# A bias that is copied into its PSUM bank by ScalarE instead of being added by two products with ones

## The diff under test

At the start TensorE puts the two bias rows into the bank once and ScalarE copies the bank to a tile `bias_rows` in SBUF. From the second duo on, ScalarE copies `bias_rows` into the bank in each step, right after it has copied the transposed x1, and the z1 products add to what is there. TensorE waits for that copy (`prefilled`) in place of `back_ready`. The start flag of the `dx` products now stands on the first product of the bank alone.

```diff
--- before.py
+++ after.py
@@ -163,6 +163,7 @@
         bias_h = sb("bias_h", [33, 2, D], F32R)
         bias_l = sb("bias_l", [33, 2, D], F32R)
         bias = sb("bias", [128, 2, D], F32R)
+        bias_rows = sb("bias_rows", [TOK, 2, D])
         rate_bias = sb("rate_bias", [TOK, 1])
         half_rate = sb("half_rate", [TOK, 1])
         table_in = sb("table_in", [TOK, 2])
@@ -254,6 +255,9 @@
         u_ready = sem("u_ready")
         x1t_filled = sem("x1t_filled")
         x1t_ready = sem("x1t_ready")
+        rows_filled = sem("rows_filled")
+        rows_ready = sem("rows_ready")
+        prefilled = sem("prefilled")
         z1_filled = sem("z1_filled")
         t1_ready = sem("t1_ready")
         s1_ready = sem("s1_ready")
@@ -569,6 +573,14 @@
                         if s.has(1):
                             act.wait_ge(z1_filled, s.n(1))
                         nc.scalar.copy(x1_t[:, :, 0:TOK], four(p_tr)[:, :, 0:TOK]).then_inc(x1t_ready, 1)
+                        if s.has(1):
+                            act.wait_ge(rows_ready, 1)
+                            act.wait_ge(t1_ready, s.n(1))
+                            act.wait_ge(back_ready, s.n(1))
+                            nc.scalar.copy(zd, bias_rows[:, :, :]).then_inc(prefilled, 1)
+                        else:
+                            act.wait_ge(rows_filled, 1)
+                            nc.scalar.copy(bias_rows[:, :, :], zd).then_inc(rows_ready, 1)
                     if s.has(-1):
                         act.wait_ge(xt_filled, s.n(-1))
                         if s.has(1):
@@ -810,8 +822,12 @@
                                       skip_group_check=True)
                     return last
 
-                def biased(dst, l):
-                    return mm(dst, bias_on[:, :], bias[:, l, :], start=False, stop=True, skip_group_check=True)
+                def biased(dst, l, start=False):
+                    return mm(dst, bias_on[:, :], bias[:, l, :], start=start, stop=True, skip_group_check=True)
+
+                for v in range(2):
+                    last = biased(zd[:, v, :], 1, v == 0)
+                last.then_inc(rows_filled, 1)
 
                 def step(s):
                     if s.has(0):
@@ -842,7 +858,8 @@
                         for v in range(2):
                             for k in range(KT):
                                 last = mm(zd[:, v, :], dz1_t[:, 2 * k + v, 0:TOK], w1_t[:, k, :],
-                                          start=(k == 0), stop=(k == KT - 1), skip_group_check=True)
+                                          start=(v == 0 and k == 0), stop=(k == KT - 1),
+                                          skip_group_check=True)
                         last.then_inc(dx_filled, 1)
                     if s.has(0):
                         pe.wait_ge(x1_ready, s.n(0))
@@ -859,12 +876,13 @@
                     if s.has(0):
                         pe.wait_ge(x1t_ready, s.n(0))
                         if s.has(1):
-                            pe.wait_ge(back_ready, s.n(1))
+                            pe.wait_ge(prefilled, s.n(1))
+                        else:
+                            pe.wait_ge(rows_ready, 1)
                         for v in range(2):
                             for k in range(KT):
-                                mm(zd[:, v, :], x1_t[:, 2 * k + v, 0:TOK], raw_w[:, 1, k, :],
-                                   start=(k == 0), stop=False, skip_group_check=True)
-                            last = biased(zd[:, v, :], 1)
+                                last = mm(zd[:, v, :], x1_t[:, 2 * k + v, 0:TOK], raw_w[:, 1, k, :],
+                                          start=False, stop=(k == KT - 1), skip_group_check=True)
                         last.then_inc(z1_filled, 1)
                     if s.has(1):
                         pe.wait_ge(dz0_ready, s.n(1))
```

## The program it belongs to

```python
def _lmm(Ws, bs, x):
    for i in range(L):                      # L = 2
        x = x + jax.nn.silu(x @ Ws[i] + bs[i])
    return x
...
keys = x @ Wk
queries = x @ Wq
values = x @ Wv
alr = (jax.nn.sigmoid(x @ Wlr + blr) * MAX_ALR).reshape(-1)

def loss_fn(params):
    Ws_, bs_ = params
    preds = _lmm(Ws_, bs_, keys).reshape(-1, D)
    tgt = values.reshape(-1, D)
    per_tok = jnp.mean((preds - tgt) ** 2, axis=-1)
    return jnp.sum(per_tok * alr)
gWs, gbs = jax.grad(loss_fn)((Ws, bs))
```

## Baseline

| what | value |
|---|---|
| time, median of 3 runs | 2616.32 us (2615.56 to 2616.78) |
| the profiled execution's own time | 2615.61 us |
| its span in the trace | 2613.6 us |
| TensorE (PE) busy | 2506.8 us, 96% |
| VectorE (DVE) busy | 1639.1 us, 63% |
| ScalarE (ACT) busy | 1572.6 us, 60% |
| GpSimd (POOL) busy | 711.0 us, 27% |
| chain that ended last | PE 68%, DVE 2%, ACT 1% |

### Its profile

How to read it: one execution, slowest core, us unless ns; L and a number is a source line. 1 busy time by engine, 2 the same in 40 slices (tenths; PEclk the granted TensorE clock), 3 DMA queues, 4 the chain that set the end, 5 groups by cost and what they waited for, 6 DMA issues and landing times.

```text
span 2613.6 us, 41043 instructions
## 1 busy us (share of the span) xinstructions
PE 2506.8 (96%) x14090; PEld 2196.5 (84%) x14090; DVE 1639.1 (63%) x2966; ACT 1572.6 (60%) x2657; POOL 711.0 (27%) x613
## 2 busy tenths in 40 slices
PE   3999999999659999999999999999999999999998
PEld 2888888888548888888888888888888888888887
DVE  3888888887455656556665655656565565656654
ACT  1665656555246666666666666666666665666665
POOL 5777777775150011101101110110101011010100
PEclk7999999999869999999999999999999999999999
DMA  4333333332231010100101010010101001110000
GB/s 131 106 107 96 112 113 97 96 90 56 75 118 40 9 48 32 49 30 11 62 11 49 32 49 24 17 43 29 49 32 41 31 14 44 32 49 17 23 10 8
DMA packets 115544, 136.10 MB, mean 52 GB/s; under 512 B 54327, under 2 KB 105370, under 8 KB 113362
## 3 DMA queue, kind: packets, MB, share of 16 engines
q1 hardware_dynamic: 115362, 133.68, 16.5%
HBM read 72.22 MB, written 49.15 MB: 46 GB/s over the span
## 4 chain that ended last, share of the span: by engine, by line
PE 68%; DVE 2%; ACT 1%; issue 1%; SPq 1%; POOL 0%; DMA 0%; ACTq 0%; DVEq 0%; POOLq 0%
PE p L1497 59%; PE p_r L1497 7%; DVE h2s L1329 1%; PE p_r L1561 1%; PE p_r L1571 1%; ACT h2s L1240 0%; PE p_r L1610 0%; SPq L1109 0%; ACT ffn_w L1297 0%; POOL ffn_w L1220 0%; DMA h1f<-in_L_ffn_W_dram 0%; PE p_r L1605 0%; SPq L1117 0%; DVE xn L1382 0%; PE p_r L1585 0%
## 5 line engine op out<-in xcount | busy, mean ns | idle before, releaser
L1497 PE MATMUL p<-ffn_w,h2s 128*125 128x256 f32 x4608 | 602.7, 282 | 4.3 <-DVE h2s L1329 4.2
L1497 PEld LDWEIGHTS p<-ffn_w,h2s 128*125 128x125 f32 x4608 | 582.9, 186 | 28.5 <-issue 6.1
L1497 PE MATMUL p<-xt_use,ffn_w 128*128 128x500 f32 x2304 | 559.0, 391 | 0.0
L1497 PE MATMUL p<-h1s,ffn_w 128*128 128x500 f32 x2304 | 553.1, 389 | 0.9 <-DVE h1s L1329 0.9
L1235 ACT ACTIVATE h2f<-p,bn_shift,bn_scale 128x500 f32<-128x500 f32 x384 | 295.7, 770 | 423.8 <-PE p L1497 423.8
L1497 PEld LDWEIGHTS p<-xt_use,ffn_w 128*128 128x128 f32 x2304 | 428.8, 188 | 87.5 <-issue 3.7
L1329 DVE TENSOR_TENSOR h2s<-h2f,h2s 128x500 fp32r<-128x500 f32 x384 | 274.9, 718 | 347.5 <-ACT h2s L1240 347.5
L1497 PEld LDWEIGHTS p<-h1s,ffn_w 128*128 128x128 f32 x2304 | 419.9, 188 | 75.5 <-DVE h1s L1329 1.3
L1329 DVE TENSOR_TENSOR h1s<-h1f,h1s 128x500 fp32r<-128x500 f32 x384 | 261.8, 686 | 310.2 <-ACT h1s L1240 309.4
L1322 DVE SCALAR_TENSOR_TENSOR acc<-p,gate,acc 125x256 f32<-125x256 f32 x768 | 332.4, 477 | 89.3 <-PE p L1497 54.1
L1235 ACT ACTIVATE h1f<-p,bn_shift,bn_scale 128x500 f32<-128x500 f32 x384 | 295.9, 771 | 78.6 <-PE p L1497 78.6
(11 more groups left out here) (214 smaller groups left out, 3179.1 us busy)
## 6 DMA issues: line engine op xcount, KB each, us to landing
x_dram<-x_t SPq DMA_DIRECT2D x96, 250.0 KB, 5.6
xin<-x_dram SPq DMA_DIRECT2D x23, 1000.0 KB, 5.7
h_dram<-hbuf SPq DMA_DIRECT2D x48, 250.0 KB
xt_use<-xt_new SPq DMA_DIRECT2D x12, 1000.0 KB, 9.8
out_dram<-acc SPq DMA_DIRECT2D x24, 500.0 KB
hin<-h_dram SPq DMA_DIRECT2D x46, 250.0 KB
rows<-in_x_dram SPq DMA_DIRECT2D x8, 1250.0 KB
rows<-in_x_dram SPq DMA_DIRECT2D x8, 1000.0 KB
```

What stands on the lines that cost most here:

```text
L1497: last = mm(dst, left(h, k), right(g, k), start=(n == 1), stop=(n == 3 * KT), skip_group_check=True)
```

## Timing with the edit

Change in run time: -0.4%.

| | before | after |
|---|---|---|
| time, median of 6 runs each | 2616.11 us (2615.45 to 2616.78) | 2606.11 us (2605.73 to 2606.43) |
| span of the profiled execution | 2613.6 us | 2604.3 us |
| PE busy | 2506.8 us | 2495.1 us |
| DVE busy | 1639.1 us | 1682.1 us |
| ACT busy | 1572.6 us | 1603.0 us |

The ratio of the times is 0.996, with a 95% interval of 0.995 to 0.9971: 10 us faster. In the rows, kz and v are TensorE's first products of a duo (`p_kz`, `p_v`); diff is the error of the layer's output that VectorE forms; m0 is a factor that VectorE forms for the gradient of the first silu; dz1 is the gradient at z1.

The account below looks back on a forecast made before the run. The prediction took TensorE to bound the gradient sweep. From 2616.3 us it took off 16 us for the bias products and added 1 us for the first filling: 2601 us, given as 2600 us, range 2594 to 2609 us.

Parts of the forecast that it names:

- TensorE sets the pace, so what it loses comes off the time.: Gradient sweep: TensorE, busy all 100 us, sets the time; its savings count in full unless another chain takes over.
- The difference, 0.33 us a step, is the gain: 16 us.: z1 group with bias, 1.96 us, against dx group without, 1.63 us: 0.33 us saved in each of 48 steps.
- Nothing of the copy lies on the path; the other engines have the room.: ScalarE's bias copy in each step: ready some 0.6 us before z1; VectorE busy 81, GpSimd 79 of 100 us.
- The filling of the tile at the start may cost about 1 us.: Start of the kernel: filling the bias tile once, two products and a copy in a row, adds about 1 us.

## Afterwards

### Why the prediction was right in its direction and too large in its size

The forecast was 2600 us (its sum gave 2601), faster, with a range of 2594 to 2609 us; 2606.11 us lies in it, because the range was wide enough for two errors that both made the forecast gain too large. The main cause of the 10 us is the one that it gave: TensorE paces the gradient sweep, and its two bias products are gone from 48 steps. With these two products taken out and nothing put in, the kernel took 2606.5 us; with the copy put in and the products kept, it took 2616.95 us, beside 2615.64 us for the kernel before in the same runs, with a step of 12.892 us against 12.894. So the products are the gain, and the copy on ScalarE costs nothing measurable by itself.

- **"TensorE sets the pace, so what it loses comes off the time."** Right: TensorE's step fell from 12.894 to 12.706 us, and everything behind the sweep moved up unchanged.
- **"The difference, 0.33 us a step, is the gain: 16 us."** This is the step that failed, a term that was mis-sized. It was read from the starts of weight loads, but the first load after the dx group leads its product by 0.21 us and the first load after the bias by 0.12 us. The time from product to product was 1.97 us for z1 with bias and 1.72 us for the same eight instructions in dx, and with the products taken out z1 took 1.729 us: 0.238 us a step. That is (0.33 - 0.238) x 48 = 4.4 us of the miss.
- **"Nothing of the copy lies on the path; the other engines have the room."** Right for the copy itself at the old pace (0.79 us ahead of z1 with the products kept), wrong for the kernel at the new one. The room was read from busy shares (VectorE 81%, GpSimd 79%), but GpSimd spends most of its idle time waiting for statistics that VectorE forms from GpSimd's own result. In the changed kernel this ring takes 10.33 us of GpSimd's work and 2.37 us of waiting, 12.70 us a step, while TensorE's products need 12.66 us. Two VectorE operations of about 0.7 us now run into GpSimd's work and take 1401 and 1153 ns on average, and TensorE waits for VectorE's results or for the copy behind them, 0.046 us a step. That this comes from GpSimd was shown by narrowing four of its operations in both kernels: the changed one's steady step fell from 12.706 to 12.660 us and its waits went, while the old one's stayed at 12.895 us. It costs 48 x 0.046 = 2.2 us. It isn't the copy's doing: with neither copy nor products the step took 12.696 us.
- **"The filling of the tile at the start may cost about 1 us."** Not seen: the sweep's first products began at 49.60 us (49.63 before), and its first two steps were 0.8 us shorter.

The account, with nothing for the start: 16 - 4.4 - 2.2 = 9.4 us, beside 9.3 us in the spans of the traces and 10.0 us in the medians.

What stays open is how much of the 2.37 us in the ring comes from VectorE being held. In the step shown VectorE's diff took 1.18 us; at the 0.69 us that it takes with GpSimd cut short it would have ended 0.49 us earlier. By that estimate the ring would take about 12.2 us without the hold, less than TensorE's 12.66 us. But narrowing GpSimd's operations shortened both the hold and the ring's own work, so no run separates them.

### What to carry to other kernels

Price an instruction of a busy TensorE by the starts of the products on both sides of it, against an equal group without it, and not by the starts of weight loads, whose lead differs with the neighbour. When the pacing engine gets faster, don't read the room of the others from their busy shares: follow what each idle stretch waits for, and if it comes back to the engine itself, add up the ring. Here GpSimd, busy for 79% of the stretch, stood in a ring of 12.70 us, under a step of 12.89 us but above the 12.66 us that TensorE's work needed. An idle ScalarE can put a bias into an accumulation bank at no cost in time, if the bank is free early enough; what is shown here is the time alone, not the values that the bank then holds.

### What the runs showed of the hardware

VectorE operations that read two tensors from SBUF did not share with GpSimd: an operation of 125 x 512 elements (m0), begun 0.47 us into a GpSimd operation, ended 0.55 us after that operation, 1.35 us in all instead of 0.68, and in 39 steps it ended 0.55 us after it, whenever it had begun. Operations that read one of their tensors from PSUM stayed at 688 and 674 ns in the same kernel. In the kernel before, two others were stretched already: the gradient behind `back` (1052 ns) and a sum over 1024 columns (2176 ns) took 692 and 1225 ns once GpSimd was cut short. The Trainium skill, "SBUF — State Buffer", section "Who interferes with whom", states that a VectorE instruction with two SBUF inputs contends with a GpSimd instruction that reads SBUF, and that the one that comes second is blocked until the first is done; the trace agrees on both.

The other was that a later copy cost so little: one more copy of 0.6 us on ScalarE ahead of the bias copy in each step changed a steady step by 0.005 us (12.706 to 12.711). VectorE stood in another phase with GpSimd in that run, m0 took 937 ns instead of 1401 on average, and the step stayed that of the ring.
